# Expert results scattered to token rows instead of gathered in the tail, with the tail in half chunks

## The edit

The number of the token's place in a tensor of results ordered by token travels with the token's row: the rows sorted by expert become 544 values wide, and ScalarE writes the place into the last 32. With each transposed tile a small load brings the 256 places into SBUF, VectorE puts places outside the used part in for rows that the tile repeats or that are empty, and GpSimd scatters the tile's result rows from SBUF to the token order. The tail reads results by plain loads. VectorE no longer computes result rows in the expert stage. Shared hidden values and residuals for the tail are loaded by ScalarE's queue, one piece per tile from the fourth tile on, instead of SyncE's. The tail works in half chunks, in the order of the list TAIL, chunk 0 uses banks 4 to 7 instead of 0 to 3, and there are three result buffers instead of two.

```diff
-        xs_d = nc.dram_tensor("rows_by_expert", (ROWS, D), BF16, kind="Internal").ap()
-        ro_d = nc.dram_tensor("results_by_tile", (TILES * TS, D), BF16, kind="Internal").ap()
+        xs_d = nc.dram_tensor("rows_by_expert", (ROWS, WIDE), BF16, kind="Internal").ap()   # WIDE = D + 32
+        ro_d = nc.dram_tensor("results_by_token", (SENT + TILES * TS, D), BF16, kind="Internal").ap()
...
 def tail_bank(c, t):
-    return 4 * (c % 2) + t
+    return 4 * ((c + 1) % 2) + t
...
+TAIL = [("down", 0, 0), ("down", 0, 1), ("down", 1, 0), ("add", 0, 0), ("add", 0, 1), ("down", 1, 1),
+        ("add", 1, 0), ("down", 2, 0), ("add", 1, 1), ("down", 2, 1), ("add", 2, 0), ("down", 3, 0),
+        ("add", 2, 1), ("down", 3, 1), ("add", 3, 0), ("add", 3, 1)]
...
# SyncE: a tile comes in
+                if s >= AHEAD:
+                    sp.wait_ge(ro_out[s % RESULTS], 32 * ((s - AHEAD) // RESULTS + 1))
+                sp.dma_start(sent_t[:, s % AHEAD, :].bitcast(BF16).rearrange("p (h w) -> p h w", w=2),
+                             xs_d[bass.ds(row, TS), D:D + 2].rearrange("(h p) w -> p h w", p=P)
+                             ).then_inc(xs_in[s % 3], 16)
-                sp.dma_start_transpose(xsT[:, s % 3, :, :], xs_d[bass.ds(row, TS), :]
+                sp.dma_start_transpose(xsT[:, s % 3, :, :], xs_d[bass.ds(row, TS), 0:D]
                                        ).then_inc(xs_in[s % 3], 16)
...
# SyncE: the tail
+            def load_results(c):
+                if c == 0:
+                    for n in range(RESULTS):
+                        sp.wait_ge(ro_out[n], 32 * len(range(n, TILES, RESULTS)))
+                if c >= 2:
+                    sp.wait_ge(f_sum, TT * (c - 1))
+                for h in range(2):
+                    ts = slice(2 * h, 2 * h + 2)
+                    for k in range(2):
+                        sp.dma_start(res_t[c % 2][:, k, ts, :], res_chunks[c, k, :, ts, :]
+                                     ).then_inc(f_rows[c % 2][h], 16)
...
# GpSimd
-            for c in range(CHUNKS):
-                if c >= 2:
-                    wait_alone(pool, f_sum, TT * (c - 1))
-                for k in range(2):
-                    for t in range(TT):
-                        pool.indirect_dma_start(
-                            out=res_t[c % 2][:, k, t, :], out_offset=None, in_=ro_d[:, :],
-                            in_offset=bass.IndirectOffsetOnAxis(result_c[:, c, k, t:t + 1], 0)
-                            ).then_inc(f_rows[c % 2], 16)
+            for s in range(TILES):
+                wait_alone(pool, sent_row, s + 1)
+                for h in range(2):
+                    wait_alone(pool, (e_act, e_dve)[h], s + 1)
+                    pool.indirect_dma_start(
+                        out=ro_d[:, :],
+                        out_offset=bass.IndirectOffsetOnAxis(sent_t[:, s % AHEAD, h:h + 1], 0),
+                        in_=ro[:, s % RESULTS, h, :], in_offset=None).then_inc(ro_out[s % RESULTS], 16)
...
# ScalarE
-                    act.activation(ring[n % RING][:, :], y_c[c % 3][:, t, :], ACT.Copy,
+                    act.copy(ring[n % RING][:, D:].bitcast(I32),
+                             sent_c[:, n:n + 1].to_broadcast([P, (WIDE - D) // 2]))
+                    act.activation(ring[n % RING][:, 0:D], y_c[c % 3][:, t, :], ACT.Copy,
                                    scale=weight[:, c, k, t:t + 1]).then_inc(c_xs, 1)
...
# VectorE, expert stage
-                    if s == 4:
-                        result_rule()
-                    if 4 <= s < 4 + CHUNKS:
-                        result_rows(s - 4)
+                    dve.wait_ge(xs_in[s % 3], 32 * (s // 3 + 1))
+                    dve.tensor_tensor(sent_t[:, s % AHEAD, :], sent_t[:, s % AHEAD, :], unused[:, s, :],
+                                      ALU.max).then_inc(sent_row, 1)
...
# TensorE, the tail
-            for c in range(2):
-                shared_down(c)
-            for c in range(2):
-                add_routed(c)
-            for c in range(2, CHUNKS):
-                shared_down(c)
-                add_routed(c)
+            for unit, c, h in TAIL:
+                if unit == "down":
+                    shared_down(c, h)
+                else:
+                    add_routed(c, h)
```

More of the change, by code:

```diff
@@ L65, in listed, with places, unsent @@
                            E ** np.arange(PACKED)]).astype(np.float32)
+def places():
+    n, p = np.arange(2 * TT * CHUNKS)[None, :], np.arange(P)[:, None]
+    c, k, t = n // (2 * TT), n // TT % 2, n % TT
+    sent = B * S * k + CH * c + P * t + p
+    return sent.astype(np.int32)
+def unsent():
+    p = np.arange(P)[:, None]
+    at = P * np.arange(TS // P)[None, :] + p
+    rows = SENT + TS * np.arange(TILES)[None, :, None] + at[:, None, :]
+    return np.concatenate([at, rows.reshape(P, -1)], 1).astype(np.float32)
 def constants():
@@ L185 @@
 ROWS = E * REGION + TS
+WIDE = D + 32
+SENT = 2 * B * S
+AHEAD = 9
+RESULTS = 3
+FIRST_IN = 3
 PACKED = 8
@@ L241, in tail_bank, with half @@
 def tail_bank(c, t):
-    return 4 * (c % 2) + t
+    return 4 * ((c + 1) % 2) + t
+def half(h):
+    return range(2 * h, 2 * h + 2)
+TAIL = [("down", 0, 0), ("down", 0, 1), ("down", 1, 0), ("add", 0, 0), ("add", 0, 1), ("down", 1, 1),
+        ("add", 1, 0), ("down", 2, 0), ("add", 1, 1), ("down", 2, 1), ("add", 2, 0), ("down", 3, 0),
+        ("add", 2, 1), ("down", 3, 1), ("add", 3, 0), ("add", 3, 1)]
 A_CHAIN = 3
@@ L283, in build @@
         empty = place(ctx, "empty", [P, 1, D], BF16)
+        unused = place(ctx, "unused", [P, TILES, TS // P], U32)
+        sent_t = place(ctx, "sent_t", [P, AHEAD, TS // P], U32)
         pos_b = place(ctx, "pos_b", [P, 16], F32)
@@ L381, in build @@
             place_c = place(a, "place_c", [P, CHUNKS, 2, TT], U32)
-            result_c = place(a, "result_c", [P, CHUNKS, 2, TT], U32)
+            sent_c = place(a, "sent_c", [P, 2 * TT * CHUNKS], I32)
+            unsent_c = place(a, "unsent_c", [P, (1 + TILES) * (TS // P)], F32)
+            place(a, "to_rows", [P, 8], F32)
             y_c += [place(a, f"y_c{n}", [P, TT, D], F32) for n in range(1, 3)]
@@ L389, in build @@
             logT_c = place(a, "logT_c", [P, CH], F32)
-            ring = [place(a, f"ring{n}", [P, D], BF16) for n in range(RING - 1)]
-            place(a, "to_hole", [P, 240], F32)
+            ring = [place(a, f"ring{n}", [P, WIDE], BF16) for n in range(RING - 1)]
+            place(a, "to_hole", [P, 192], F32)
             wp_c = place(a, "wp_c", [P, DC, D], F32)
@@ L398, in build @@
             silu = place(a, "silu", [P, 2, CH], F32)
-            ring.append(place(a, f"ring{RING - 1}", [P, D], BF16))
+            ring.append(place(a, f"ring{RING - 1}", [P, WIDE], BF16))
         with ExitStack() as a:
@@ L408, in build @@
                 gr = place(t, "gr", [P, 2, MT, TS], BF16)
-                ro = place(t, "ro", [P, 2, 2, D], BF16)
+                ro = place(t, "ro", [P, RESULTS, 2, D], BF16)
             y_t = [place(a, f"y_t{n}", [P, TT, D], F32) for n in range(2)]
@@ L542, in build @@
         e_dve = sem("e_dve")
-        ro_out = [sem(f"ro_out{n}") for n in range(2)]
+        ro_out = [sem(f"ro_out{n}") for n in range(RESULTS)]
         g_in = [sem(f"g_in{n}") for n in range(CHUNKS - 1)]
-        f_rows = [sem(f"f_rows{n}") for n in range(2)]
+        f_rows = [[sem(f"f_rows{n}{h}") for h in range(2)] for n in range(2)]
         f_sum = sem("f_sum")
@@ L825, in _ @@
                     sp.wait_ge(x1_stored, 16 * CHUNKS)
-                    sp.wait_ge(g_out, 16 * 4 * (CHUNKS - 1))
                     sp.dma_start(s2_raw[:, :, :], sw2.rearrange("m p n -> p m n")).then_inc(s2_in, 16)
[L828 to L831, removed]
+            for c in range(2):
+                load_results(c)
             for c in range(CHUNKS):
+                if c + 2 < CHUNKS:
+                    load_results(c + 2)
                 for h in range(2):
@@ L1119, in act_experts, with tail_in @@
                         act.copy(s2_hi[:, :, :], s2_raw[:, :, :]).then_inc(s2_split, 1)
-                expert_store(TILES - 2)
                 expert_out(TILES - 1)
[L1122 to L1128, removed]
+            def tail_in(n):
+                if n == 0:
+                    act.wait_ge(c_glo, MT * CHUNKS)
+                    act.wait_ge(g_out, 16 * 4 * (CHUNKS - 1))
+                    act.wait_ge(x1_stored, 16 * CHUNKS)
+                if 0 <= n < 4 * (CHUNKS - 1):
+                    c, k, part = n // 4, n // 2 % 2, n % 2
+                    rows, tiles = G_PARTS[part]
+                    act.dma_start((gin_hi[c], gin_lo[c])[k][rows, tiles, :].bitcast(F32),
+                                  g_d[c, k, rows, tiles, :]).then_inc(g_in[c], 16)
+                n -= 4 * (CHUNKS - 1)
+                if 0 <= n < 4:
+                    c, h = divmod(n, 2)
+                    ts = slice(2 * h, 2 * h + 2)
+                    act.dma_start(x1_t[c][:, ts, :], x1_d[c, :, ts, :]).then_inc(f_x1[c], 16)
```

(101 more changed lines are left out.)

79 lines of the change are left out of this document (27 added, 52 removed).

## The computation

```python
def _L0_ffn_ref(x, gate_w, w1, w2, w3, sw1, sw2, sw3, expert_bias):   # 2048 tokens, D 512, hidden 352
    xt = x.reshape(bs * slen, dim)
    scores = sigmoid(xt @ gate_w.T)                                    # 8 experts
    _, sel = top_k(scores + expert_bias[None, :], 2)
    top_scores = take_along_axis(scores, sel, axis=1)
    order = argsort(sel.reshape(-1), stable=True)
    tok_idx = order // 2
    routed_in = xt[tok_idx] * top_scores.reshape(-1)[order][:, None]
    routed_out = _grouped_swiglu(routed_in, w1, w2, w3, num_tokens_per_expert)   # bf16
    shared = silu(xt @ sw1.T) * (xt @ sw3.T) @ sw2.T
    return shared.at[tok_idx].add(routed_out)

x = x + layernorm(attention(layernorm(x)))
x = x + layernorm(_L0_ffn_ref(layernorm(x), ...))
```

## Baseline

| | before |
|---|---|
| median of 3 runs | 820.85 us (820.69 to 823.36) |
| profiled execution | 818.93 us, span 816.9 us |
| TensorE (PE) matmul busy | 756.9 us, 93% |
| TensorE weight loads busy | 485.0 us |
| VectorE / ScalarE / GpSimd busy | 480.3 / 377.2 / 241.3 us |
| DMA engines, busy share and GB/s, 680 to 700 us | 1.03, 273 |
| the same, 700 to 720 us | 1.09, 292 |
| the same, 780 to 790 us | 0.81, 285 |
| the same, 790 to 800 us | 0.92, 321 |

### Profiler output for the unedited kernel

One profiled execution on the slowest core, in us unless ns is written; L12 is line 12 of the kernel. 1 busy time (PEld: TensorE's weight loads), 2 busy tenths in 40 slices (PEclk: granted clock), 3 DMA queues, 4 the chain that ended last, 5 costly groups with the idle time before them and its releaser, 6 DMA issues. The chain is left out here.

```text
span 816.9 us, 13917 instructions
## 1 busy us (share of the span) xinstructions
PE 756.9 (93%) x4660; PEld 485.0 (59%) x4674; DVE 480.3 (59%) x1170; ACT 377.2 (46%) x712; POOL 241.3 (30%) x201
## 2 busy tenths in 40 slices
PE   4999999989999999999899999899999799999964
PEld 4878777745555555545455443365747567777643
DVE  6534447766666666666566324468778536645176
ACT  5221222126666565656566647354467635444011
POOL 6300031262323434343334111113453710000571
PEclk9999999979999999999999999999999699999988
DMA  8844776570445687878974043243742449974375
GB/s 277 322 155 172 245 264 191 196 182 2 106 90 119 127 166 149 164 144 168 263 153 113 23 150 103 87 135 125 251 168 85 155 97 258 303 184 104 98 252 191
DMA packets 108353, 133.44 MB, mean 163 GB/s; under 512 B 51392, under 2 KB 70464, under 8 KB 107264
## 3 DMA queue, kind: packets, MB, share of 16 engines
q1 hardware_dynamic: 86304, 106.84, 45.9%
q0 software_dynamic: 15728, 19.73, 11.5%
q10 hardware_dynamic: 6256, 6.03, 2.2%
HBM read 84.53 MB, written 50.59 MB: 165 GB/s over the span
## 5 line engine op out<-in xcount | busy, mean ns | idle before, releaser
L1238 DVE CUSTOM_DVE_ANT_0 ps<-ps,alibi 128x1024 f32<-128x1024 f32 (+7 forms) x256 | 191.7, 776 | 107.3 <-PE ps L1674 80.4
L1029 ACT ACTIVATE probs<-ps,key_bias 128x512 f32<-128x512 f32 (+3 forms) x384 | 193.3, 583 | 128.3 <-PE ps L1759 87.8
L877 POOL TENSOR_SCALAR alibi<-rel_b,slp 128x1024 f32<-128x1024 f32 x32 | 91.1, 2846 | 249.6 <-DVE rowmax L1238 172.0
L1775 PE MATMUL ps<-probs,ones 128*32 128x512 f32 (+3 forms) x768 | 145.5, 500 | 0.0
L1775 PE MATMUL ps<-probs,v_st 128*32 128x512 f32 (+3 forms) x672 | 126.5, 497 | 0.2 <-ACT raw L1049 0.2
L1674 PE MATMUL ps<-k_st,q_st 96*128 96x512 f32 (+3 forms) x288 | 98.2, 395 | 5.2 <-DVE rowmax L1238 4.6
L1752 PE MATMUL ps<-q_st,k_st 98*128 98x512 f32 (+3 forms) x288 | 79.3, 362 | 4.4 <-ACT probs L1029 3.7
L1674 PEld LDWEIGHTS ps<-k_st,q_st 96*128 96x128 f32 x288 | 47.2, 189 | 52.6 <-DVE rowmax L1238 34.7
L1775 PEld LDWEIGHTS ps<-probs,v_st 128*32 128x32 f32 x672 | 33.9, 110 | 58.7 <-issue 25.6
L1895 PE MATMUL ps<-xsT,w13r 128*128 128x256 bf16 (+1 forms) x552 | 66.0, 275 | 1.4 <-DVE g_c L1541 1.3
L1895 PEld LDWEIGHTS ps<-xsT,w13r 128*128 (+1 forms) x552 | 56.6, 106 | 13.2 <-issue 2.9
(11 more groups left out here) (193 smaller groups left out, 1305.6 us busy)
## 6 DMA issues: line engine op xcount, KB each, us to landing
qk_split<-qk_out SPq DMA_DIRECT2D x32, 512.0 KB, 3.5
q_st<-qk_split SPq DMA_DIRECT2D x36, 256.0 KB, 4.1
k_st<-qk_split SPq DMA_DIRECT2D x36, 256.0 KB, 6.3
results_by_tile<-ro ACTq DMA_DIRECT2D x23, 256.0 KB, 3.2
w13r<-in_w POOLq DMA_DIRECT2D x16, 352.0 KB, 7.7
v_rows<-v_out SPq DMA_DIRECT2D x16, 256.0 KB, 2.0
attended<-raw SPq DMA_DIRECT2D x16, 256.0 KB, 5.2
att_c<-attended SPq DMA_DIRECT2D x4, 1024.0 KB, 6.4
```

What stands on the lines that cost most here:

```text
L877: pool.tensor_scalar(alibi[h % 2][:, :], rel_b[:, :], slp[:, it % GROUPS, h:h + 1], None, ALU.mult).then_inc(b_alibi, 1)
L1029: act.activation(probs[:, v % 4, e, 0:width], ps[:, score_bank(v, e), 0:width], ACT.Exp, bias=key_bias[it % 2][:, 2 * pair + e, j - 4 * qc ...
L1238: dve.tensor_tensor_reduce(scores, scores, alibi[h % 2][:, S - width:S], 1.0, -3e38, ALU.add, ALU.max, rowmax[:, h, i:i + 1]).then_inc(b_m ...
L1775: last = pe.matmul(ps[row:row + HD, VALUE_BANK, q0 - CH * qc:CH], lhsT, probs[:, v % 4, e, 0:width], start=j == 0, stop=j == 4 * qc + 3, t ...
```

## Measured

Faster: a run takes 0.58% less time than it did.

The changed kernel takes 817.56 us (median of 12, 812.64 to 823.71), the kernel before beside it 821.01 us (12 runs, 818.49 to 825.2): ratio 0.9942, 95% interval 0.9922 to 0.9962, so some 4.8 us faster (3.1 to 6.4; the two medians themselves differ by 3.5 us). The profiled execution took 820.56 us with a span of 818.8 us, 3 us above its median; a second one of the same code took 817.7 us with a span of 815.9.

A forecast was written before the change was run, and what follows sets the result against it. The prediction took TensorE to set the tail's pace, with a vector chain and a store behind its last addition. 820.85 - 9.5 (tail) + 2.5 (ahead of the experts) = about 814; predicted 813.5 us, 809 to 819 in 8 cases of 10.

The forecast's parts named there:

- 9.5 were forecast: Tail: about -9.5 us from TensorE's shorter work and earlier start, against a longer end on VectorE.
- TensorE's share of the tail: Tail, last result copy to last addition: gapless TensorE work without gathers, 50.0 - 6.4 - 3.4 = about 40.5 us.
- an earlier start: Tail: TensorE can begin some 0.8 us earlier, as chunk 0 uses banks that the result copies do not read.
- The lower clock: Tail, the stretch with granted clock 0.66: about 3.4 us of 10 are lost to it.
- The end of the tail: Last two halves meet on VectorE: first addition to last sum 8.6 us before, two half chains in a row about 9.6.
- Ahead of the experts: Before the first expert product: place copies and small loads put +2.5 us on a path with hardly any slack.
- ScalarE's 32 copies of 0.2 us: Ahead of the experts: ScalarE writes the place beside each of 32 rows, about 0.2 us each.
- the small load: Ahead of the experts: each tile has one small load ahead of its transpose, part of the +2.5 us.
- The way to the slower side: Expert stage: 4-byte loads and scatters delay TensorE 0.7 us in each of 23 tiles, +16 us, about 829; slower overall 0.09.

## Looking back

### Why the kernel became 4.8 us faster, and why 7.4 were forecast

The main cause is the tail. The kernel before gathered the routed results by 32 indirect loads that began only behind the last result, and TensorE waited 6.4 us for the second chunk's and ran behind it at the lower clock. Scattering each tile's results in the expert stage lets the tail read them by plain loads, and the tail (from the beginning of VectorE's last result copy to the end) shrank from 60.8 and 61.4 us to 53.2 us (in the mean of all traces by 7.7 us, where 9.5 were forecast). About 3 us were lost again in other stages. The measured 817.56 us lie inside the forecast's range of 809 to 819 us, and the forecast was right on what gains. That the sum came within 4 us of its point, 813.5, is in part luck: two effects that were not foreseen, +2.9 and -1.2 us, partly cancel.

**TensorE's share of the tail (forecast 40.5 us, less 0.8 for an earlier start).** The size was right: 39.8 us against 50.0, without a wait and at the full clock. Two small errors cancel in it. The lower clock had cost 2.5 us and not 3.4, since TensorE still idled for 1.9 of the 6.8 us at that level (50.0 - 6.4 - 3.4 is also 40.2 and not 40.5), and the first product started 1.3 us earlier relative to the last result copy and not 0.8. With plain loads alone, in the old kernel, the tail went from 60.9 to 56.1 us, and the whole became as much faster (ratio 0.9938) as with the full change (0.9942). The Trainium skill, "TensorE: Matmul & The Clock Gate", section "What's actually happening", has an idle TensorE fall to the lower clock; the traces agree, with the granted clock 0.66 from 780 to 790 us in the wait of before and behind it, and 1.00 there without it.

**The end of the tail (forecast 1 us longer).** In the tail this is the term that was mis-sized. The forecast looked for VectorE only at the last two halves. The trace shows VectorE without a pause from the first addition on, eight half chunks (statistics, normalisation and residual of two blocks) of 4.6 us one after the other, 36.8 us, where the old kernel's VectorE took 8.1 us for a whole chunk (774.61 to 782.74), since one chain of small operations served four blocks. It ended 9.4 us behind TensorE instead of 6.7, so the end grew by 2.7 us. Two runs show it. With the units in their old order the first addition came 4.2 us later, the tail took 57.4 us, and the whole gain was gone (ratio 1.0006). With one operation per half moved to ScalarE, the residual taken one half late and the first half of the last chunk added earlier, the tail took 49.9 us. So the half chunks by themselves are no gain: they pay because, with the new order, the first addition comes 5.4 us sooner behind the last result copy than in the old kernel with plain loads (12.6 against 18.0 us). What the change of banks is worth was not tested alone.

**Ahead of the experts (forecast +2.5 us).** The forecast was too high, and its reason partly wrong. From the attention's last value product to the first expert product six traces of kernels with the change's small load and copies show 142.6 to 144.4 us (mean 143.4), five with the old code 141.2 to 143.1 (mean 142.0): 1.4 us, half of it behind the last list of the places in the rows sorted by expert, which VectorE writes ahead of GpSimd's last scatters of tokens. ScalarE's 32 copies of 0.2 us, the larger part of the reasoning, cost nothing; with 28 of them left out nothing became faster, since the next large operation begins 0.1 us behind the copy. With the small load behind the transpose the stretch from the last list of places took 20.2 us where it had taken 23.1 and 21.0, and TensorE's wait ended with VectorE and not with a load. But the old kernel, without any small load, shows 20.2 to 22.0 us, so the cost of the small load is not shown.

**What was not foreseen: the attention.** Its code is untouched, yet its last value product began at 527.3 and 526.2 us against 521.4 and 524.3. The old kernel with nothing but the new addresses in DRAM and SBUF was 2.9 us slower (ratio 1.0035, 1.0007 to 1.0062, so 0.6 to 5.1 us). In its trace the clock falls to half for 6.8 us near 410 us, behind a wait of TensorE of 2.9 us; but the old kernel once waited 2.8 us there without a fall, so how the addresses act is not shown. The nine stores in 4-byte pieces, with which the changed kernel clears the places of empty rows, were a rival and fell (0.9991 with them added to the old kernel). Which of the addresses does it is open; traces with the new addresses and without the fall occur too (2 of 10), and one of four with the old addresses has it.

**The way to the slower side (transposes delayed in the expert stage, 829 us).** It did not happen: in the first two traces of each kernel the stage took 94.4 and 93.5 us against 93.5 and 94.2, with a scatter pair of 2.5 us per tile beside it and DMA shares from 0.85 to 1.01. Over all traces the stage even became shorter: 93.2 to 94.4 us in nine with the change's code (mean 93.5), 93.5 to 95.6 in five with the old (mean 94.7). No run tests why.

The terms together: tail -7.7, ahead of the experts +1.4, expert stage -1.2 (means of traces), the addresses +2.9 (by the ratio of one kernel), which makes -4.6 beside the measured -4.8 (interval -3.1 to -6.4). So close a match is more than the terms can bear, since the addresses' alone is known to 2 us either way.

### What to carry to other kernels

When a wait of TensorE is taken away, lay VectorE's whole chain of the stage end to end before summing: if it has no gap behind its first input, the stage's length is "first input plus all chains", and the order that brings the first input sooner is worth more than the shape of the pieces. Halving the pieces repeats the small operations (twice 4.6 us against 8.1 for the whole). And compare stages that the change does not touch: a few microseconds there can be addresses, and only several traces of each kernel tell them from the scatter.

### What the runs showed of the hardware that was not expected

- A small copy by ScalarE (0.2 us) ahead of a large activation adds nothing to the pair's period of 0.72 us.
- With residual additions on GpSimd to the end, GpSimd's closing drain ended 6.5 us behind its last operation (807.15 to 813.6 us), and the span ended with it. In the changed kernel it also ended 6.4 us behind the last scatter (769.76 to 776.2), which cost nothing, since 42 us of the tail were still to come.
- Two of VectorE's operations on 128x2 elements took 0.67 and 0.75 instead of 0.17 us beside GpSimd's additions, and each ended within 0.1 us of the end of a GpSimd addition of 1.26 us (800.19 and 801.41 beside 800.16 and 801.39 us); the reciprocal between them kept its 0.17 us. The Trainium skill, "SBUF — State Buffer", section "SBUF: two separate sides", has the two engines share a port pair of SBUF that one of them holds for its whole instruction, where VectorE's operation has two SBUF inputs or uses both ports. The trace agrees for the second operation, which reads two tiles in SBUF; for the first, with one input, it does not show which ports it used.
- Addresses alone changed the time by 0.35% (0.07 to 0.62%, one kernel).
